# The second feed-forward product computed for two row tiles at a time in seven block products

**Trace summary.** One profiled execution on the slowest core, in us unless ns is written; L12 is line 12 of the kernel. 1 busy time (PEld: TensorE's weight loads), 2 busy tenths in 40 slices (PEclk: granted clock), 3 DMA queues, 4 the chain that ended last, 5 costly groups with the idle time before them and its releaser, 6 DMA issues.

```text
span 1172.5 us, 18418 instructions; the slowest of 8 cores (1164.5 to 1172.5 us)
## 1 busy us (share of the span) xinstructions
PE 1135.4 (97%) x5514; PEld 524.1 (45%) x5514; DVE 660.2 (56%) x1329; ACT 508.4 (43%) x793; POOL 240.8 (21%) x316
## 2 busy tenths in 40 slices
PE   4899999999999999999999998999999999999998
PEld 2344444444444444444444443444444444444443
DVE  4576664444444465656666645666655666666553
ACT  2224364343433245555555432444444444444432
POOL 3300221111111122232223352211112221111000
PEclk9999999999999999999999999999999999999999
DMA  9965798599999869999999997734444444453434
GB/s 280 331 197 145 188 271 188 157 252 226 214 239 226 217 171 235 244 235 225 241 258 240 232 248 208 189 99 99 101 104 104 100 104 104 105 107 86 86 90 114
DMA packets 208930, 212.83 MB, mean 182 GB/s; under 512 B 162752, under 2 KB 162752, under 8 KB 208832
## 3 DMA queue, kind: packets, MB, share of 16 engines
q1 hardware_dynamic: 179200, 109.40, 40.0%
q0 software_dynamic: 29632, 102.25, 32.0%
HBM read 146.84 MB, written 29.36 MB: 150 GB/s over the span
## 4 chain that ended last, share of the span: by engine, by line
PE 76%; DMA 4%; issue 1%; DVE 0%; ACT 0%; ACTq 0%; DVEq 0%; SPq 0%; POOLq 0%
PE pb L781 36%; PE pb L760 35%; PE pb L807 5%; DMA pt<-pr 3%; DMA stg<-w_c 1%; PE pb L801 1%; ACT pr L1072 0%; DVE fb L883 0%; DVE stg L955 0%; DVE xr L965 0%; DVE mx L915 0%; DVE obT L1024 0%; PE pb L819 0%; ACTq L1071 0%; ACTq L1067 0%
## 5 line engine op out<-in xcount | busy, mean ns | idle before, releaser
L781 PE MATMUL pb<-big,pt 128*128 128x512 bf16 (+1 forms) x2048 | 468.6, 380 | 7.6 <-DMA pt<-pr 7.6
L760 PE MATMUL pb<-big,tin 128*128 128x512 bf16 (+1 forms) x2048 | 467.2, 379 | 1.2 <-PEq L210 1.2
L781 PEld LDWEIGHTS pb<-big,pt 128*128 128x128 bf16 x2048 | 200.3, 98 | 251.0 <-issue 11.5
L760 PEld LDWEIGHTS pb<-big,tin 128*128 128x128 bf16 x2048 | 199.7, 98 | 239.0 <-issue 1.6
L906 DVE SCALAR_TENSOR_TENSOR fb<-pb,st,big 128x512 f32<-128x512 f32 x128 | 95.6, 747 | 135.3 <-PE pb L760 91.4
L883 DVE TENSOR_SCALAR_CACHE_REDUCE fb<-pb 128x512 f32<-128x512 f32 x128 | 87.9, 688 | 143.8 <-PE pb L760 126.2
L1093 ACT ACTIVATE fb<-fb 128x512 f32<-128x512 f32 x128 | 80.1, 626 | 190.1 <-DVE fb L906 189.9
L671 POOL DMA_DIRECT2D stg<-w_c x116 | 62.1, 537 | 346.9 <-DVE stg L955 147.9
L1131 ACT ACTIVATE stg<-stg,st 128x1024 f32<-128x1024 f32 x64 | 77.5, 1238 | 122.5 <-DMA stg<-w_c 121.9
L339 PE MATMUL pb<-xnT,wk 128*128 128x512 bf16 x512 | 115.8, 384 | 4.7 <-ACT xnT L479 4.7
L1072 ACT ACTIVATE pr<-fb,st 128x512 bf16<-128x512 f32 x128 | 90.5, 710 | 53.8 <-DVE st L891 53.8
(11 more groups left out here) (91 smaller groups left out, 697.6 us busy)
## 6 DMA issues: line engine op xcount, KB each, us to landing
stg<-w_c POOLq DMA_DIRECT2D x116, 512.0 KB, 6.9
wv<-x_keys SPq DMA_DIRECT2D x16, 512.0 KB, 8.0
tab<-rope_c SPq DMA_DIRECT2D x32, 256.0 KB, 9.3
x<-x_keys SPq DMA_DIRECT2D x16, 512.0 KB, 14.1
xr<-x_keys SPq DMA_DIRECT2D x16, 512.0 KB, 7.5
partial<-xr SPq DMA_DIRECT2D x16, 512.0 KB, 5.3
stg<-x_keys POOLq DMA_DIRECT2D x16, 512.0 KB, 5.3
xr<-partial SPq DMA_DIRECT2D x16, 512.0 KB, 4.3
```

Source lines behind the costliest of these rows:

```text
L760: mm = e.matmul(FB[k % 4][:], tin[t % 2][:, j * 128:(j + 1) * 128], (big0[:, c * 4096 + j * 512:c * 4096 + (j + 1) * 512] if t < 16 else w ...
L781: return e.matmul(bank[h][:], pt[:, c * 512 + s * 128:c * 512 + (s + 1) * 128], (big1[:, c * 4096 + s * 1024 + h * 512:c * 4096 + s * 1024 ...
```

**Timings so far.**

| what | value |
|---|---|
| time, median of 3 (range) | 1171.65 us (1169.93 to 1176.05) |
| the profiled execution's own time | 1174.06 us |
| its span on the slowest core | 1172.5 us (cores 1164.5 to 1172.5) |
| PE busy | 1135.4 us, 97% |
| PE weight loads (overlapped) | 524.1 us, 45% |
| DVE busy | 660.2 us, 56% |
| ACT busy | 508.4 us, 43% |
| POOL busy | 240.8 us, 21% |
| chain that ended last | PE 76%, DMA 4%, issue 1% |

**Task.**

```python
xn = layernorm(x)                               # x: [4, 4096, 1024] float32
x  = x + attention(xn) + ffn(xn)

def ffn(x):
    h = layernorm(x, gamma, beta)
    h = qlinear(h, w1, b1)                      # w1: [4096, 1024]
    h = gelu(h)                                 # exact
    return qlinear(h, w2, b2)                   # w2: [1024, 4096]

def qlinear(x, w, b):
    sx = 127 / clip(max(abs(x), axis=-1), eps);  xq = clip(round(x * sx), -128, 127)
    sw = 1 / clip(mean(abs(w)), eps);            wq = clip(round(w * sw), -1, 1)
    return einsum('bsd,hd->bsh', xq, wq) / (sx * sw) + b
```

**Patch.** The second feed-forward product of two row tiles (256 rows) is computed as a 2 by 2 block product: rows by tile, the 4096 hidden elements in two halves, the 1024 output columns in two halves. Seven block products of 16 matmuls each (`block`) replace the eight that two tiles took as 128 matmuls. Their left operands are halves of the transposed hidden tiles, or sums and differences of those, which DVE makes in fp16 (`row_sum`, eight instructions for a pair); their right operands are three quarters of w2 and four sums of quarters, seven columns of 512, so that a stored chunk of w2 has 7168 fp8 values a partition where it had 4096; DVE makes the sums while it quantises w2 (four instructions of 512 elements for each two pieces). The pieces of w2 pass through three staging buffers where there were four. The products are combined into the output rows by eleven DVE instructions for a pair (`out_part`) in place of four, with two copies out of PSUM on ACT (`copy_block`). Hidden values stay fp16 through the transpose, the odd tile of a pair has a transposed buffer of its own, and PE's order interleaves the seven products with the front products of the next pair. All values are whole numbers that these types hold.

```diff
-    w2q_d = nc.dram_tensor("w2q_sp", [8, 128, 4096], F8).ap()
+    w2q_d = nc.dram_tensor("w2q_sp", [8, 128, 7168], F8).ap()
...
+    def qsrc(k):
+        return wsrc(k) if k < 32 else wsrc(32 + (k - 32) // 2 + 16 * (k % 2))
...
-            wofx = [sb(es_b, f"wofx{i}", [128, 1024], F8) for i in range(2)]
-            wof = [stg[:, 4608 + i * 256:4608 + (i + 1) * 256].bitcast(F8) for i in range(2)] + [w[:] for w in wofx]
+            wof = [stg[:, 4608 + i * 256:4608 + (i + 1) * 256].bitcast(F8) for i in range(4)]
+            wpr = [stg[:, 4608:5632].bitcast(F8), stg[:, 3072:4096].bitcast(F8)]
...
+            w2s = [big1[:, c * 4096:c * 4096 + 3584].bitcast(F8) for c in range(8)]
+            ae = pt.bitcast(F16)[:].rearrange("p (c f) -> p c f", c=8)
+            ao = big0.bitcast(F16)[:].rearrange("p (c f) -> p c f", c=8)[:, :, 3072:3584]
+            sm = wv.bitcast(F16)[:].rearrange("p (m c f) -> p m c f", m=4, c=4)
+            m1 = ob.bitcast(F32)[:]
+            p5c = obT.bitcast(F32)[:]
+            u2, u3 = bb[:, 0:512], bb[:, 512:1024]
...
+            def block_bank(p, m):
+                return pb[4 + (7 * p + m) % 4]
...
+            def slot(q, k):
+                return wpr[q % 2][:, k * 512:(k + 1) * 512]
...
+            def stage_buf(k):
+                return wst[k % 4] if k < 32 else wst[(k - 32) % 3]
...
+                        if t >= 18:
+                            p = (t - 16) // 2
+                            e.wait_ge(p_pr, 7 * (p - 1) + (5 if t % 2 else 2))
+                            e.wait_ge(p_s, 8 * p)
...
-                        if k < 60:
-                            stage(64 - NA + k + 4)
...
+                        if k < 31:
+                            stage_round(k + 4)
+                        elif 32 <= k < 61:
+                            stage_round(k + 3)
...
-                        e.wait_ge(p_wq, k + 1)
-                        e.dma_start(out=wdst(k), in_=wof[k % 4]).then_inc(p_sp[k % 4], 16)
+                        if k < 32:
+                            e.wait_ge(p_wq, k + 1)
+                            e.dma_start(out=w1dst(k), in_=wof[k % 4]).then_inc(p_sp[k % 4], 16)
+                        elif k % 2:
+                            q = (k - 32) // 2
+                            e.wait_ge(p_tq, 4 * q + 4)
+                            e.dma_start(out=w2dst(q), in_=wpr[q % 2][:, 0:3584]).then_inc(p_s2[q % 2], 16)
...
+                    def block(p, m, lhs, col, hf):
+                        for k in range(8 * hf, 8 * hf + 8):
+                            c, s = k // 4, k % 4
+                            mm = e.matmul(block_bank(p, m)[:], lhs[:, c, s * 128:(s + 1) * 128],
+                                          w2s[k // 2][:, (k % 2) * 3584 + col * 512:(k % 2) * 3584 + (col + 1) * 512],
+                                          start=(k == 0), stop=(k == 15))
+                        if hf:
+                            mm.then_inc(p_pr, 1)
+
+                    def p1(p, hf):
...
+                        for c in range(2 * hf, 2 * hf + 2):
+                            e.wait_ge(p_tr[c], 16 * (17 + 2 * p))
+                        block(p, 0, ae[:, 0:4, :], 0, hf)
...
+                    def p2(p, hf):
...
+                        block(p, 1, ae[:, 4:8, :], 5, hf)
...
+                    def p5(p, hf):
...
+                        e.wait_ge(p_s, 8 * p + 1 + hf)
+                        block(p, 2, sm[:, 0], 1, hf)
...
+                    def p6(p, hf):
...
+                        e.wait_ge(p_s, 8 * p + 3 + hf)
+                        block(p, 3, sm[:, 1], 3, hf)
...
+                    def p4(p, hf):
...
+                            e.wait_ge(p_cp, 2 * p + 1)
+                        block(p, 4, ao[:, 4:8, :], 4, hf)
...
+                    def p3(p, hf):
...
+                            e.wait_ge(p_od, 11 * p + 1)
+                        e.wait_ge(p_s, 8 * p + 7 + hf)
+                        block(p, 5, sm[:, 3], 6, hf)
...
+                    def p7(p, hf):
...
+                            e.wait_ge(p_cp, 2 * p + 2)
+                        e.wait_ge(p_s, 8 * p + 5 + hf)
+                        block(p, 6, sm[:, 2], 2, hf)
...
+                            if c < 4:
                                 front(i + 1, c + 4)
+                    for c in range(4):
+                        front(17, c)
+                    out_transposes(15)
+                    front(17, 4)
+                    out_product(15, 0)
+                    front(17, 5)
+                    out_product(15, 1)
+                    front(17, 6)
+                    front(17, 7)
+                    for p in range(8):
+                        t = 18 + 2 * p
+                        if p < 7:
+                            front(t, 0)
+                        if p:
+                            p7(p - 1, 0)
+                        if p < 7:
+                            front(t, 1)
+                        if p:
+                            p7(p - 1, 1)
+                        if p < 7:
+                            front(t, 2)
+                            front(t, 3)
+                        for n, (f, hf) in enumerate(((p1, 0), (p1, 1), (p2, 0), (p2, 1))):
+                            f(p, hf)
+                            if p < 7:
+                                front(t, 4 + n)
+                        if p < 7:
+                            for c in range(4):
+                                front(t + 1, c)
+                        for n, (f, hf) in enumerate(((p5, 0), (p5, 1), (p6, 0), (p6, 1))):
+                            f(p, hf)
+                            if p < 7:
+                                front(t + 1, 4 + n)
+                        for hf in range(2):
+                            p4(p, hf)
+                        for hf in range(2):
+                            p3(p, hf)
+                    for hf in range(2):
+                        p7(7, hf)
...
+                        if k < 32:
+                            dst, src = wof[k % 4], wob
+                        elif k % 2:
+                            dst, src = wpr[q % 2][:, 2560:3584], wob
+                        else:
+                            dst = wpr[q % 2].rearrange("p (s f) -> p s f", s=8)[:, 0:8:7, :]
+                            src = wob.rearrange("p (s f) -> p s f", s=2)
+                        e.tensor_scalar(out=dst, in0=src, scalar1=1.0, scalar2=None,
                                         op0=ALU.min, saturate=False).then_inc(p_wq, 1)
-
-                    def out_made(t, h):
-                        j = t - 16
-                        e.scalar_tensor_tensor(out=xr[j % 2][:, h * 512:(h + 1) * 512], in0=OB[t % 2][h][:],
-                                               scalar=stc(SC2 + t % 2), in1=xr[j % 2][:, h * 512:(h + 1) * 512],
-                                               op0=ALU.mult, op1=ALU.add).then_inc(p_od, 1)
-
-                    for i in range(-1, 32):
-                        if i >= 16:
+                        if k >= 32 and k % 2:
+                            e.wait_ge(p_wq, k + 1)
+                            e.tensor_tensor(out=slot(q, 1), in0=slot(q, 7), in1=slot(q, 0), op=ALU.subtract, saturate=False).then_inc(p_tq, 1)
+                            e.tensor_tensor(out=slot(q, 2), in0=slot(q, 6), in1=slot(q, 7), op=ALU.subtract, saturate=False).then_inc(p_tq, 1)
+                            e.wait_ge(p_tq, 4 * q + 2)
+                            e.tensor_tensor(out=slot(q, 3), in0=slot(q, 2), in1=slot(q, 0), op=ALU.add, saturate=False).then_inc(p_tq, 1)
+                            e.wait_ge(p_tq, 4 * q + 3)
+                            e.tensor_tensor(out=slot(q, 4), in0=slot(q, 5), in1=slot(q, 3), op=ALU.subtract, saturate=False).then_inc(p_tq, 1)
...
+                    def out_part(p, n):
...
+                        def scaled(dst, src, t):
+                            e.scalar_tensor_tensor(out=dst, in0=src, scalar=stc(SC2 + t % 4), in1=dst,
+                                                   op0=ALU.mult, op1=ALU.add).then_inc(p_od, 1)
+
+                        if n == 1:
...
+                            e.wait_ge(p_pr, 7 * p + 2)
+                            scaled(lo[0], block_bank(p, 1)[:], te)
+                        if n == 2:
...
+                            scaled(lo[0], m1, te)
+                        if n == 3:
...
+                            e.wait_ge(p_pr, 7 * p + 4)
+                            e.tensor_tensor(out=u2, in0=block_bank(p, 3)[:], in1=m1, op=ALU.add).then_inc(p_od, 1)
+                        if n == 4:
...
+                            scaled(hi[1], p5c, to)
+                        if n == 5:
+                            scaled(hi[0], p5c, te)
+                        if n == 6:
...
+                            scaled(lo[1], block_bank(p, 4)[:], to)
+                        if n == 7:
...
+                            scaled(hi[0], block_bank(p, 5)[:], te)
+                        if n == 8:
...
```

(155 more changed lines are left out.)

119 lines of the change are left out of this document (79 added, 40 removed).

**After the run.** The edit cost 5.1% of the run time.

The changed kernel takes 1232.16 us (median of 4, 1230.5 to 1235.59), the kernel before 1172.49 us beside it: a ratio of 1.051, 95% interval 1.0473 to 1.0548, slower by 59.7 us. The profiled execution took 1233.22 us, its span is 1231.7 us (cores 1219.8 to 1231.7).

A forecast was written before the change was run, and what follows sets the result against it. PE was taken to bound the stretch from 760 to 1140 us. The terms 27.6 - 4 - 2 - 1.5 - 7 + 3 gave 16 us saved, from 1171.65 to 1156 us, range 1143 to 1176.

The forecast's parts named there:

- A pair saves 16 matmuls, 27.6 us in all: Feed-forward block products on PE: 8 pairs times 16 matmuls at 0.2155 us removed, 27.6 us; a pair takes 51.7, not 55.2.
- DVE's 44 to 48 us of work fit into 51.7, so 4 us of waits are enough: Feed-forward pairs: DVE's 33.5 us become 44 to 48 of 51.7; 4 us of PE waits allowed over all pairs.
- A row sum costs 0.61 to 1.22 us: DVE, feed-forward pairs: eight 1024-element sums cost 9.8 us at the float32 sum's 1.220 us, half if fp16 goes twice as fast.
- Attention loses 7 us, to the sums of w2 on DVE and the three staging buffers: Attention, where w2 is quantised: 64 sums add 39 us on DVE, with three staging buffers; late rounding delays exp, 7 us allowed.
- The hand-over gives 3 us back: Between attention and feed-forward: a whole front product goes ahead of the first block product, counted as 3 us back.
- the wait of the last pair for its row sums: End of the feed-forward stretch: the last pair's row sums have little cover, 2 us allowed.
- a longer last combination: End of the kernel: combining the last products into output rows takes longer, 1.5 us allowed.
- The way to the other side that was named: DVE limits both stretches: pairs save about nothing, four attention tiles lose 3 to 4 us each, 1184 us; chance of slower 0.14.

**Why the prediction was wrong.**

**The main cause.** The forecast was 1156 us, faster; the kernel took 1232.16, 59.7 slower than before. It is slower because in every pair of row tiles PE stalls twice, some 2 us for the eviction of a front bank and 4.6 us for the next input tile, and the stalls lower its clock (0.94 instead of 1.00 from 760 to 1140 us). Both come of what the change adds: eight row sums on DVE, two of which GpSimd slows, and transposes that wait for them on SP's queue ahead of the input tile's. With both causes taken out, by issuing the next input tile's two transposes ahead of the hidden tile's eight and by cutting GpSimd's gamma and beta work to one column, the kernel took 1172.03 us, 60.1 less, and the steady stretch ran without a gap at full clock; the gain lies behind the first block product (from there to the end 385.2 us instead of 443.7 on the slowest core). Either edit alone gave 37.5 or 43.1 us, more than half each, because both lie on one chain: the row sums end late, only then may the even tile's transposes start, and the input tile stands behind them.

**"A pair saves 16 matmuls, 27.6 us in all."** Right in size: 128 matmuls fewer, and in the gap-free run a pair takes 51.8 us, as forecast (51.7).

**"DVE's 44 to 48 us of work fit into 51.7, so 4 us of waits are enough."** The first half holds: in the gap-free run, with GpSimd's work cut, DVE is busy 276.7 of 350 us, 40.9 us a pair. The step that failed is the conclusion from busy share to waits. From the first block product on, the changed kernel took 443.7 us for matmuls worth 379.3, 64 us lost (3.2 of them at the end, as before) where 4 and 3.5 for the end were allowed. What I left out was the order of SP's queue: the transposes of an even tile wait for all row sums of the pair before, and I checked only that engines had time, not what stands behind that wait. The diff shows the wait (`p_s`, 8 for each pair) and the kernel shows that the input tile is issued behind it.

**"A row sum costs 0.61 to 1.22 us."** Three of four did, 0.68 to 0.69 us. The second took 2.84 us each time that GpSimd's instructions ran beside it, and 0.68 with these cut to one column. GpSimd starts then of all times because ACT's normalisation of a later row, which releases it, follows the first four roundings of the tile, as the row sums do on DVE. The Trainium skill, "SBUF — State Buffer", section "Who interferes with whom", says that a VectorE instruction with two inputs in SBUF contends with a GpSimd instruction that reads SBUF, and calls the port pair that the two engines share an exclusive lock. The trace agrees: two sums took 5.61 us beside GpSimd instructions of 2.37 and 2.61 us, and 0.68 us each without them.

**The clock was not in the sum.** In the changed kernel's steady stretch 31.4 of 350 us on one core were gaps and another 16.7 us went into matmuls at the lower level: eight matmuls behind a 4.61 us wait took 3.57 us instead of 1.89. The same products without waits ran at 1.00, so the operands do not lower it.

**"Attention loses 7 us, to the sums of w2 on DVE and the three staging buffers."** On the slowest core the last attention product ended 14.6 us later. The sums cost 0.69 us each, near the assumed 0.61, and DVE went from 76.1 to 92.0 us in the 125 us stretch, but without nearly all of them the kernel still took 1232.31 us. Three staging buffers put into the kernel before, with the order of loads that goes with them, cost 11.0 us by medians (interval 7 to 12). But that run does not repeat the delay: its last piece of w2 was loaded 3.8 us later than before and its last attention product ended 5.2 us later (means of the cores), where the changed kernel was 15.6 and 15.0 us late, and PE waited mostly at other places. The buffers can be part of it; the rest, the larger stores of w2 among the candidates, is open.

**"The hand-over gives 3 us back."** From the end of the last attention product to the first block product the changed kernel took 36.6 us for some 24.6 us of work instead: PE waited 3.7 us for the transposed attention output and 3.9 for the third input tile, and ran part of it at the lower clock. With both edits in the kernel it still took 29.6 to 39.9 us a core. With the third input tile's transposes issued ahead of the chunk transposes there too it took 26.1 us on every core: the same queue order. The time stayed (1173.51 against 1172.03 us), as PE then waited 1.0 to 5.8 us for the fourth input tile, behind the odd tile's eight transposes; 4.2 of the 8.5 us gained on the mean of the cores came back behind the first block product, and where the rest went is open. The hand-over and the attention steps are where the saved 27.6 us went when the pairs ran without waits.

**Right:** the wait of the last pair for its row sums (forecast 2 us, 1.5 measured), and a longer last combination (1.5 us forecast; from the last matmul to the end 4.7 us instead of 3.2).

**The way to the other side that was named**, DVE as the limit of both stretches, 1184 us, is not what happened either: DVE idled over a fifth of the steady stretch in every one of these kernels except the one with the transposes ahead alone, where it was busy 297 of 350 us, the sums slowed by GpSimd among it.

**What to carry to other kernels.**

When a change adds a wait to an instruction on a shared in-order queue, list what is issued behind it and when each is needed; the busy shares of the engines say nothing of that. A chain that frees a buffer (here the row sums) sets the start of all that overwrites it, so its length counts, also on an engine with time to spare. A gap of PE is to be priced with the slower matmuls behind it: here 31.4 us of gaps brought 16.7 us more.

**What the runs showed of the hardware.**

- Two fp16 sums of 1024 elements on DVE, 0.68 us each alone, took 2.84 us each beside GpSimd instructions of 2.4 to 2.6 us on other buffers.
- A transpose holds SP's queue for 1.17 us or more before the next one goes out: eight took 11.43 us in the steady stretch. At the hand-over, while w2 was loaded, single ones took up to 7.9 us (both edits, slowest core).
- The sum of two fp8 tiles of 512 elements took 0.69 us on DVE, as long as 1024 elements in fp16.
